# A gated cross-attention and routed FFN kernel: reordered engine programs, with three PSUM banks for the up-projections and two for the transposed tiles

**Profile.** One profiled execution on the slowest core, in us unless ns is written; L12 is line 12 of the kernel. 1 busy time (PEld: TensorE's weight loads), 2 busy tenths in 40 slices (PEclk: granted clock), 3 DMA queues, 4 the chain that ended last, 5 costly groups with the idle time before them and its releaser, 6 DMA issues.

```text
span 166.7 us, 4400 instructions
## 1 busy us (share of the span) xinstructions
PE 142.7 (86%) x1343; PEld 128.5 (77%) x1343; DVE 100.1 (60%) x543; ACT 82.2 (49%) x161; POOL 91.6 (55%) x137
## 2 busy tenths in 40 slices
PE   6379999867999999586948999999999999999900
PEld 6178977657587778476947998999999999999800
DVE  1732679898557889879994587643544544444200
ACT  0403469582479731285782555465465466652200
POOL 3503340924667787586800677777777745554440
PEclk9956999997599999869996999999999999999995
DMA  3599999700110111054114111255551110010000
GB/s 103 119 279 269 315 335 333 183 2 0 37 33 32 36 49 55 32 113 114 36 46 89 47 53 51 80 140 137 138 140 36 46 36 31 31 35 21 7 6 0
DMA packets 23770, 15.21 MB, mean 91 GB/s; under 512 B 7225, under 2 KB 21692, under 8 KB 23748
## 3 DMA queue, kind: packets, MB, share of 16 engines
q1 hardware_dynamic: 21024, 10.59, 25.4%
q0 software_dynamic: 2272, 4.27, 7.6%
q10 hardware_dynamic: 452, 0.07, 0.2%
HBM read 10.12 MB, written 5.26 MB: 92 GB/s over the span
## 4 chain that ended last, share of the span: by engine, by line
PE 54%; issue 15%; DVE 11%; POOL 10%; DMA 3%; POOLq 1%; SPq 1%; DVEq 0%
PE banks_o L1145 20%; PE banks_v L1136 9%; PE bank_p L1136 5%; PE bank_q L1136 4%; POOL mv L354 3%; PE bank_x L1128 3%; POOL scratch L404 2%; PE banks_v L1004 2%; PE bank_q L987 2%; PE banks_o L1028 2%; DMA tok<-scratch 1%; DVE rows L662 1%; PE bank_p L1017 1%; DMA scratch<-rows,row_at 1%; PE bank_x L972 1%
## 5 line engine op out<-in xcount | busy, mean ns | idle before, releaser
L404 POOL DMA_INDIRECT scratch<-rows,row_at x32 | 31.5, 984 | 23.6 <-DVE row_at L641 16.3
L1145 PE MATMUL banks_o<-w_sb,hT 128*128 x312 | 42.0, 280 | 0.3 <-issue 0.3
L1145 PEld LDWEIGHTS banks_o<-w_sb,hT 128*128 128x128 f32 x312 | 38.7, 195 | 0.6 <-issue 0.5
L854 DVE SCALAR_TENSOR_TENSOR tok<-banks_o,tok 128x128 f32<-128x128 f32 x39 | 13.6, 350 | 32.4 <-PE banks_o L1145 32.3
L440 POOL DMA_INDIRECT out_dram<-tok,token_at x22 | 21.5, 978 | 14.9 <-DVE tok L854 12.1
L467 ACT COPY w_now<-w_sb 128x512 f32 x39 | 23.6, 612 | 6.5 <-issue 6.5
L1136 PE MATMUL banks_v<-toknT,w_now 128*128 128x128 f32 x152 | 20.2, 276 | 0.0
L354 POOL TENSOR_TENSOR mv<-mv,minus_half 128x4 f32<-128x4 f32 (+1 forms) x6 | 7.4, 1228 | 22.5 <-DVE mv L577 22.5
L440 POOL DMA_INDIRECT out_dram<-tok x17 | 16.7, 981 | 5.2 <-issue 4.6
L1136 PEld LDWEIGHTS banks_v<-toknT,w_now 128*128 128x128 f32 x152 | 18.5, 192 | 0.1
L518 ACT ACTIVATE hT<-banks_v 128x512 f32<-128x512 f32 x19 | 11.3, 596 | 13.5 <-PE banks_v L1136 12.7
(11 more groups left out here) (174 smaller groups left out, 269.9 us busy)
## 6 DMA issues: line engine op xcount, KB each, us to landing
w_sb<-in_L_ffn_W_dram SPq DMA_DIRECT2D x16, 256.0 KB, 5.6
tok<-scratch SPq DMA_DIRECT2D x39, 66.0 KB, 2.1
x_all<-in_x_dram SPq DMA_DIRECT2D x4, 256.0 KB, 5.1
ctx<-in_ctx_dram SPq DMA_DIRECT2D x8, 128.0 KB, 5.3
x_all<-in_x_dram SPq DMA_DIRECT2D x2, 512.0 KB, 5.3
scratch<-pad_rows SPq DMA_DIRECT2D x1, 528.0 KB, 7.3
scratch<-rows,row_at POOLq DMA_INDIRECT x32, 2.3
out_dram<-tok,token_at POOLq DMA_INDIRECT x22
```

The costliest lines, as they stand in the source:

```text
L404: nc.gpsimd.indirect_dma_start(out=scratch, out_offset=bass.IndirectOffsetOnAxis(ap=row_at[:, g * GT + t:g * GT + t + 1], axis=0), in_=row ...
L854: nc.vector.scalar_tensor_tensor(out=tok[j][:, 0:D], in0=y_ps[j % 2], scalar=tok[j][:, SCALE:TOKEN], in1=tok[j][:, 0:D], op0=ALU.mult, op1 ...
L1145: last = nc.tensor.matmul(y_ps[j % 2], hT[j % DEEP][:, c * P:(c + 1) * P], w2_sb[:, bass.ds(w_at[j] + c * D, D)], start=(c == 0), stop=(c ...
```

**Timings so far.**

| | us |
|---|---|
| median of 3 runs | 167.66 |
| runs | 167.5 to 168.76 |
| profiled execution, whole | 168.54 |
| its span | 166.7 |

**Reference program.**

```python
def attention(x, ctx):
    q = x @ Wq + bq
    k, v = ctx @ Wk + bk, ctx @ Wv + bv
    return softmax(q @ k.T) @ v

def ffn(x):
    route = sigmoid(x @ Wr + br)
    best, p = argmax(route), max(route)
    return p * (gelu(x @ W1[best]) @ W2[best])

x = x + tanh(g_xattn[0]) * attention(layernorm(x), ctx)
x = x + tanh(g_ffn[0]) * ffn(layernorm(x))
```

**Patch.** The order of the work is written anew on all five engines, and two PSUM banks change hands. The arithmetic stays, but for the shift of the softmax of groups 5 to 7, which goes into the exponential's bias.

1. Startup. x and ctx are loaded group by group in turns; W1 and W2 are one load each. wr and the two gates (now one row of two numbers) are loaded by ScalarE's queue, and a matmul spreads the gates over the partitions. bq is loaded as a row and a matmul makes it a column. TensorE folds before it waits for wr, and has two repeats of filler in place of three and five. VectorE's statistics and GpSimd's rstd1 go by single groups.
2. Attention loop. prefix and count_groups run one iteration later, between ctx's transposes and the values. On VectorE the softmax shift stands ahead of the residuals, and the stage-0 table comes in two parts, the second behind softmax(7). ScalarE takes the exponentials of the logits after copying the probabilities. For groups 5 to 7 VectorE takes only the negated maximum, and ScalarE does four exponentials with it as bias.
3. FFN. VectorE's, ScalarE's and TensorE's orders at the start are new; the transposes run two tiles ahead of the up-projection, through two banks, and the up-projections have three. The last table ends at j=9 in place of j=8.
4. GpSimd. rstd2(g+2) stands behind three of group g's scatters in place of two, and the scatters of groups 6 and 7 alternate with outputs of finished tiles.

```diff
+UPS = 3
-        h_ps = [bank_q, bank_p, banks_v[:, 0, :], banks_v[:, 1, :]]
+        tT_ps = [bank_x[:, 0:P], banks_v[:, 1, 0:P]]
+        h_ps = [bank_q, banks_v[:, 0, :], bank_p]
...
         def lead(j):
-            return 4 if j < 10 else 3 if j < 20 else 2
+            return UPS if j < 20 else 2
...
             load_x(0)
             sp.dma_start(wq_sb[:], Wq).then_inc(fold_w_in, 16)
             load_ctx(0)
-            load_x(1)
-            sp.dma_start(gates[:, 0:1], g_xattn.partition_broadcast(P)).then_inc(gates_in, 16)
-            sp.dma_start(gates[:, 1:2], g_ffn.partition_broadcast(P)).then_inc(gates_in, 16)
-            sp.dma_start(wr_sb[:], Wr).then_inc(route_w_in, 16)
...
+            for g in range(1, NG):
+                load_x(g)
+                load_ctx(g)
...
@@ ScalarE
-                if live(k - 2):
-                    exp_logits(k - 2)
                 if live(k + 1):
                     copy_qT(k + 1)
                 copy_probsT(k)
+                if live(k - 2):
+                    exp_logits(k - 2)
...
+            copy_w1(0)
+            copy_w1(1)
+            exp_logits(NG - 2)
             nc.scalar.activation(gelu_table[:], tanh_gates[:], ACT.Gelu)
+            copy_w1(2)
+            copy_w1(3)
             for j in range(FFN_TILES):
                 if j == 3:
-                    exp_logits(NG - 2)
                     exp_logits(NG - 1)
...
@@ VectorE
             def softmax_shift(g):
                 dve.wait_ge(scores_done, g + 1)
+                if g >= BIASED:
+                    after(dve, probs_ready, g - 1)
+                    nc.vector.tensor_reduce(rowmax[:], s_ps, AX.X, ALU.max, negate=True).then_inc(max_done, 1)
+                    return
...
+                if k == NG - 1:
+                    sum_tiles(0)
+                    pass_experts(0)
+                    place_tiles(0)
                 if k == 0:
                     normalise(2, 0, GT)
-                if k < 3:
-                    layer_stats1(k + 3)
+                    layer_stats1(3)
+                    layer_stats1(4)
                 choose_and_stats(k - 2, k - 1)
-                if k - 2 in STAGE_AT:
-                    count_tiles(STAGE_AT[k - 2])
-                    sum_tiles(STAGE_AT[k - 2])
-                    pass_experts(STAGE_AT[k - 2])
-                    place_tiles(STAGE_AT[k - 2])
-
+                if k == 1:
+                    layer_stats1(5)
+                    layer_stats1(6)
+                if k == 2:
+                    layer_stats1(7)
+                if k == NG - 2:
+                    count_tiles(0)
...
-            choose_and_stats(-1, NG - 1)
+            choose_and_stats(NG - 2, -1)
             copy_transposed(2)
             normalise_tile(3)
...
@@ TensorE
+                    if k - 2 in STAGE_AT:
+                        count_groups(STAGE_AT[k - 2])
+                    if live(k - 3):
+                        prefix(k - 3)
                     project_values(k)
...
                 attend(k)
-                if live(k - 2):
-                    prefix(k - 2)
-                if k - 1 in STAGE_AT:
-                    count_groups(STAGE_AT[k - 1])
+            count_groups(1)
+            prefix(NG - 3)
...
                 for n in range(j + lead(j), j + 1 + lead(j + 1)):
-                    transpose_tile(n + 1)
+                    transpose_tile(n + 2)
                     up(n)
```

More of the change, by code:

```diff
@@ L209, in pf_ps @@
             return at.rearrange("p (t e) -> p t e", t=GT)
-        x_in = [sem(f"x_in{i}") for i in range(len(STATS1))]
+        x_in = [sem(f"x_in{g}") for g in range(NG)]
         ctx_in_sem = [sem(f"ctx_in{g}") for g in range(NG)]
@@ L422, in _, with scatter_tile @@
             rstd1(5)
[L423 removed]
+            rstd1(6)
             rstd2(1)
[L425 to L436 removed]
+            rstd1(7)
+            def scatter_tile(j):
                 pool.wait_ge(y_added, j + 1)
@@ L505, in exp_scores @@
             def exp_scores(g):
-                act.wait_ge(shifted_ready, g + 1)
                 after(act, probsT_done, g - 2)
-                nc.scalar.activation(probs[g % 2][:], shifted[g % 2][:], ACT.Exp).then_inc(probs_ready, 1)
+                if g < BIASED:
+                    act.wait_ge(shifted_ready, g + 1)
+                    nc.scalar.activation(probs[g % 2][:], shifted[g % 2][:], ACT.Exp).then_inc(probs_ready, 1)
+                else:
+                    act.wait_ge(max_done, g + 1)
+                    for t in range(GT):
+                        last = nc.scalar.activation(probs[g % 2][:, t, :], s_ps[:, t, :], ACT.Exp,
+                                                    bias=rowmax[:, t:t + 1])
+                    last.then_inc(probs_ready, 1)
             def exp_logits(g):
@@ L920, in _ @@
             normalise_tile(6)
+            sum_tiles(1)
+            place_of_group(NG - 2)
             pass_experts(1)
+            place_rows(NG - 2)
             place_tiles(1)
-            scale_logits(NG - 1)
-            bias_logits(NG - 1)
             for j in range(FFN_TILES):
@@ L1102, in _ @@
                 else:
-                    keep_busy(2, tT_ps)
+                    keep_busy(2, tT_ps[0])
                 if live(k + 1):
```

290 lines of the change are left out of this document (139 added, 151 removed).

**Effect.** Change in run time: -5.5%.

The changed kernel takes 159.8 us in the median of ten runs (158.42 to 163.16), against 168.81 for the kernel before in the same comparison; the ratio is 0.9451, with a 95% interval from 0.9406 to 0.9495. The forecast was 159.5 in a range from 156.5 to 165.0. The profiled execution took 160.1, its span is 158.1.

A forecast was written before the change was run, and what follows sets the result against it. The prediction took the kernel as bound by TensorE, with stretches where other engines keep it waiting. Terms -3.8 - 2.8 - 2.1 + 2.1 - 3.0 + 1.35 = -8.3 from 168.54, less 0.88, gave 159.5, range 156.5 to 165.0.

The forecast's parts named there:

- the term of -3.8: Startup: with folds ahead of the wait for wr and fewer fillers, scores(0) start at 14.0 to 14.3 against 18.02.
- the upper bound of -5.0: Startup: the most to be won, if no dropped filler time comes back as waiting and the clock holds.
- the fillers' 1.4: Startup: three of five fillers dropped save 1.40, of which 1.1 was taken to come back as waiting for VectorE.
- the lower bound: Startup: wr and gates land as late on ScalarE's queue as br, 5.7 after issue, so only -2.8 is won.
- k=2 and k=3: Attention iterations: later prefix and group-by-group statistics remove TensorE's waits, -2.8; the next keeps its clock, -2.1.
- The way to the first tile: k=7 to up(0): GpSimd's scatters and VectorE's order hold the first tile, so 2.1 of 8.7 won is given back.
- FFN start: From up(0) to the steady loop: new order of choices and transposes two tiles ahead win -3.0, bounds 0 and -5.5.
- Tile 17: First tile of the last stage: table and group 7's scatters make its load late, costing +1.35, bounds 0 to 4.
- Rival 2: FFN start and tile 17: gain given back as GpSimd's outputs stand between group 7's scatters; 163.5, chance 0.14.
- The biased exponentials: Softmax of groups 5 to 7: four exponentials with bias replace subtraction and one exponential; set at nothing, up to +2.5.
- The slower rival: Iterations k=0 to k=3: VectorE keeps TensorE waiting and it falls to half clock; 168.8 or 171.9, chance 0.08.

The follow-up runs named there:

- r1: Changed kernel with group 7's four scatters together and the outputs of tiles 4 to 7 after them; 157.47 us, ratio 0.9324.
- r11: Changed kernel with three and five repeats of startup filler, as before the change, in place of none and two; 159.73 us, ratio 0.9536.
- r6: Changed kernel with the load of wr back on SP's queue, behind x(1); 160.46 us, ratio 0.9597.
- r12: Changed kernel with the load of wr on SP's queue behind x(2), without the gates' loads ahead of it; 161.06 us, one run.
- r7: Changed kernel with prefix(k-2) and the counts at the end of iteration k again; 162.47 us, ratio 0.9698.
- r8: Changed kernel with the stage-0 table finished ahead of softmax(7) again; 160.62 us, ratio 0.9476.
- r9: Changed kernel with 8, 7 and 4 filler repeats in TensorE's waits between the last attention product and the first up-projection; 161.64 us, ratio 0.9607.
- r2: Changed kernel with each step of the last table one tile earlier, at j=4 to 8 instead of 5 to 9; 161.79 us, ratio 0.9522.
- r3: Changed kernel with tiles transposed one tile ahead of the up-projection instead of two; 159.55 us, ratio 0.9397.
- r4: Changed kernel with four PSUM banks for up-projections, one for the transposed tile, transposes one ahead; 161.06 us, ratio 0.9563.

**Why the prediction came true.**

The places where time is won and lost are the forecast ones; two terms have the wrong size, and some causes behind the others are not those that were named.

*Startup.* The step that failed is the term of -3.8, which measured -5.7, beyond even the upper bound of -5.0. It was worked out with durations of the half-clock rows; the profiled execution ran at full speed: ctx(0)'s transposes, the folds, wr's mean and the projection. Scores(0) at 14.0 to 14.3, as forecast, is what the executions with the half-speed startup show (14.24 to 14.56).

```profile
5.36 0.65 PE L992 MATMUL bank_x<-ident,ctx 128*65 128x128 f32 x4
5.95 0.44 PE L1081 MATMUL banks_v<-wkT_sb,wqT_sb 128*128 128x65 f32 x2
...
6.31 0.37 PE L1084 MATMUL banks_o<-wr_sb,averaging 128*128 128x8 f32 x2
...
8.78 1.10 PE L999 MATMUL bank_q<-xnT,wqk_sb 128*128 128x512 f32 x2 [0.32 <-ACT xnT L473]
```

The same transposes and the projection in an execution with the half-speed startup (r1):

```profile
5.44 1.12 PE L991 MATMUL bank_x<-ident,ctx 128*65 128x128 f32 x4
...
9.75 2.05 PE L998 MATMUL bank_q<-xnT,wqk_sb 128*128 128x512 f32 x2
```

A second part has no term in the prediction. TensorE reaches ctx(0) 0.7 earlier, at 5.36 instead of 6.08, since its first transpose no longer waits for bq, loaded as a column before and as a row now (before, then the changed kernel):

```profile
5.51 0.33 PE L1060 MATMUL bank_p<-ident,wq_sb 128*128 128x128 f32 x1 [1.02 <-DMA bq_col<-in_L_xattn_bq_dram]
```

```profile
4.41 0.42 PE L1075 MATMUL bank_p<-ident,wq_sb 128*128 128x128 f32 x1
```

No run puts the column back; the row is all that shows it. Of the fillers' 1.4, all comes back as waiting and not 1.1: in r11 six more repeats move scores(0) by -0.1. And the lower bound, that wr lands as late as br, did not come: it took 2.9. The Trainium skill, page "DMA: Bandwidth & Descriptors", section "Issuing engines are not separate DMA queues", says that starting loads on several engines saves only the time to issue them. The trace agrees to 0.5: wr took 2.9 on ScalarE's queue and 3.4 on SP's (r6). What I had drawn from it, that the startup would therefore end at its lower bound, did not follow, since an issue 1.1 earlier in the same queue, with one load of x and one of ctx fewer ahead, also landed 0.9 sooner after it (r6 against r12).

*k=2 and k=3.* Near in size, -5.7 against -4.9. The cause is shown in part: putting prefix back (r7) brings back 0.89 of the 2.08 and 1.6 of the 5.7, and no half clock in k=3. The rest went with the other reordering of these iterations, the statistics by single groups among it, and no run takes that back by itself; that k=3 lost its clock to the waits of k=2 is argued and not shown.

*The way to the first tile.* Given back 2.9 where 2.1 was forecast. GpSimd was earlier than I said (last scatter of group 3 at 57.71, not 60), and the chain behind scale_logits(6) is the one that I named, but 2 earlier: rstd2(6) starts at 62.85, not near 65. It follows the third scatter of group 4, as forecast, and then waits 0.29 more for VectorE's statistics (L727), so the two end almost together. VectorE is busy for 12.26 of these 13.53, so its own work nearly fills the way, and r8 shows that its order counts for 1.0. TensorE's wait there costs twice, since up(0) and up(1) then run at half clock (2.08 and 1.47; 1.16 and 1.06 with the fillers of r9).

*FFN start.* -3.8 against -3.0, within its bounds.

*Tile 17.* The step that failed most: +1.35 measured +3.75, near the end of its bounds at 4. The arrival was near (99.29 against 100.3), but by luck: the last scatter ended at 94.5 and not near 97, and the tile followed it by 4.8 and not by 3.7 at most; besides, 97 and 3.7 make 100.7. TensorE came 2.7 earlier than forecast (12.3 won ahead of it, not 9.6), all the sooner to stand there, and the half clock behind the wait was put into a rival and not into the term. Rival 2 named this mechanism, outputs between group 7's scatters; r1 shows that it is the cause, r2 that the table is not, and r3 that the second tile of lead helps to make it. The half clock is not a fixed part of it: in r7 and r12 TensorE waits 2.55 there and stays at 1.00.

*The biased exponentials* cost nothing, as set. An estimate from the figures of the Trainium skill, page "ScalarE: Activation LUTs", section "What ACT_TABLE_LOAD costs", was 1.05 to 1.33 for the four; the trace has 0.93, and the measurement decides.

*The slower rival* did not come: no iteration of the attention loop was at half clock, in r7 neither, with 0.74 to 0.96 of waiting in each.

Open: why the startup has two speeds; how much of wr's lateness came from the gates' loads; which part of the new order took the larger share of the waits in k=2 and k=3; why r4 and r6 are slower in the whole time; why the clock falls behind the wait at tile 17 in some executions and not in others.

**What to carry to other kernels.**

When a change wins time ahead of a load whose arrival another engine sets, find that arrival first: here 12.3 us were won and 3.75 paid back at one tile, and an edit that sped up only the stretch ahead of it (r9) brought nothing by itself. Instructions that can wait (outputs of finished tiles) don't belong between those that the next stage waits for, even where their engine seems to have room: four scatters moved together brought more than any of these runs' edits to TensorE's order. And price a wait of TensorE with the clock that may fall behind it: 2.56 of waiting at tile 17 cost 3.75 in the changed kernel, where r7 and r12 waited as long and kept full clock.

**What was not expected of the hardware.**

The profile's granted clock is 1.00 throughout the startup of both kinds of execution, yet ctx(0)'s transposes take 0.65 in the one and 1.12 in the other and the projection 1.10 and 2.05, with no wait in between; so the clock column of a stretch does not tell all, and the durations of one known matmul should be read beside it. The first fillers show the same in every execution: 2.93 for 12, 0.24 each, at a column of 1.00, where eight take 1.11, 0.14 each, at 10.21 in the changed kernel.

In r7 five waits of 0.74 to 0.96, one in each of the iterations k=2 to k=6, left every iteration at full speed, while one of 1.74 in the startup (r12) was followed by half-speed matmuls. Nor does the length of a wait alone decide: at tile 17 the changed kernel waits 2.56 and falls to 0.50, and r7 and r12 wait 2.55 and stay at 1.00.
